# First attention layer: stacked score products, probabilities in the queries' place, value blocks last, and a separate order for the last batch

## The edit

The high and low queries of each pair of heads are stacked by DMA in the rows of one tile `QS0` (32 rows high, 32 low, 32 high), with the negated maxima in 20 more rows; the keys are stacked to match in `KS0` (high, high, low, and the table of ones). A score tile is then one product over 116 rows. The maxima go to the ten slots of `QS0` by one copy of ScalarE and three DMAs. The probabilities of a pair are written over its stacked queries, and the attention output over the first three of them; so all three value blocks of a half come after its ten score tiles. SyncE takes over the load of the keys, and the start's loads are issued in three parts. The last batch's second half has its own order, LAST, in which the column maxima of the second layer stand between the steps of its half s = 1.

```diff
-ATTEND0 = ([("sT", 0), ("sT", 1), ("sT", 2), ("sT", 3)], [("sT", 4), ("sT", 5), ("pv", 0)],
-           [("sT", 6), ("sT", 7)], [("sT", 8), ("sT", 9), ("pv", 1)], [("pv", 2)])
+ATTEND0 = ([("sT", 0), ("sT", 1), ("sT", 2), ("sT", 3)], [("sT", 4), ("sT", 5)], [("sT", 6), ("sT", 7)],
+           [("sT", 8), ("sT", 9)], [("pv", 0), ("pv", 1), ("pv", 2)])
+
+
+SEG = [slice(0, 32), slice(32, 64), slice(64, 96)]
+SHIFT = slice(96, 96 + H0)
+SPREAD = [1, 3, 6, PAIRS0]
...
+START = [("clear",), ("load_first", 0), ("keys", 0), ("store_keys",), ("load_first", 1), ("split_query",), ("split0", 0, 0), ("load0", 0),
+         ("blocks0", 0),
...
-STEADY = [("handover", 0, 1), ("load_x", 1, 0), ("load0", 1), ("blocks0", 1), ("project1", 0, 1, 0),
-          ("project1", 0, 1, 1), ("split0", 1, 0), ("project1", 0, 1, 2), ("naturals", 0, 1, 0),
+STEADY = [("handover", 0, 1), ("load_x", 1, 0), ("load0", 1), ("project1", 0, 1, 0),
+          ("project1", 0, 1, 1), ("split0", 1, 0), ("blocks0", 1), ("project1", 0, 1, 2), ("naturals", 0, 1, 0),
...
-          ("channel_values", 0, 11), ("channel_end", 0), ("tokens", 0), ("tokens_back", 0), ("maxima0", 1, 1, 2),
-          ("maxima0", 1, 1, 3), ("token_scores", 0), ("shift0", 1, 1), ("token_softmax", 0), ("attend0", 1, 1, 0),
+          ("channel_values", 0, 11), ("maxima0", 1, 1, 2), ("channel_end", 0), ("maxima0", 1, 1, 3), ("shift0", 1, 1),
+          ("tokens", 0), ("tokens_back", 0),
+          ("token_scores", 0), ("token_softmax", 0), ("attend0", 1, 1, 0),
           ("spread", 0), ("final", 0, 0), ("attend0", 1, 1, 1), ("final", 0, 1), ("project1", 1, 0, 0),
...
+LAST = [("handover", 1), ("project1", 1, 0), ("project1", 1, 1), ("project1", 1, 2), ("naturals", 1, 0), ("naturals", 1, 1),
+        ("naturals", 1, 2), ("naturals", 1, 3), ("maxima1", 1, 0), ("maxima1", 1, 1), ("maxima1", 1, 2), ("maxima1", 1, 3),
+        ("channel_maxima", 0), ("shift1", 1), ("channel_maxima", 1), ("scores1", 1, 0), ("channel_maxima", 2),
+        ("scores1", 1, 1), ("channel_maxima", 3), ("scores1", 1, 2), ("channel_maxima", 4), ("scores1", 1, 3),
+        ("channel_maxima", 5), ("values1", 1), ("channel_maxima", 6), ("reciprocals1", 1), ("channel_maxima", 7),
+        ("normalize1", 1), ("channel_maxima", 8), ("split_o1", 1), ("channel_maxima", 9), ("channel_maxima", 10),
+        ("output1", 1, 0), ("channel_maxima", 11), ("output1", 1, 1), ("channel_shift",), ("output1", 1, 2),
+        *(("channel_values", i) for i in range(12)), ("channel_end",), ("tokens",), ("tokens_back",), ("token_scores",),
+        ("token_softmax",), ("spread",), ("final", 0), ("final", 1)]
+TURN = [(name, *which) for name, ahead, *which in STEADY if ahead] + [(name, *which) for name, ahead, *which in STEADY if not ahead]
+FIRST_HALF = [(name, *which) for name, ahead, *which in STEADY if ahead]
...
+        R1.last = {n: i for i, n in enumerate(names_of(FIRST_HALF + LAST))}
...
+        KS0 = loaded("KS0_sb", "ones0", [P, PAIRS0, P])
...
-        KT0 = sb("KT0", [P, 2, 3, NK])
-        KB0H, KB0L = sb("KB0H_sb", [P, H0, NK], F32R), sb("KB0L_sb", [P, H0, NK], F32R)
+        nmaxT1 = sb("nmaxT1", [P, HALF], F32R)
+
+        KT0, KTS = sb("KT0", [P, 3, NK]), sb("KTS", [96, PAIRS0, NK])
+        mKS = sb("mKS", [96, 2])
+        nmaxT0 = sb("nmaxT0", [P, HALF], F32R)
+        KB0H = sb("KB0H_sb", [P, H0, NK], F32R)
+
+        QS0 = loaded("QS0", "P0", [P, PAIRS0, HALF])
+        P0 = home["P0"]
+        o0 = P0[:, 0:3]
         V0 = sb("V0_sb", [P, F])
         XH, XL = sb("XH", [P, 3, HALF], F32R), sb("XL", [P, 2, HALF], F32R)
         q0H, q0L = sb("q0H", [P, 3, HALF], F32R), sb("q0L", [P, 2, HALF], F32R)
-        o0 = sb("o0", [P, 3, HALF])
         nmax0 = sb("nmax0", [P, QT, H0])
-        P0 = sb("P0", [P, SLOTS, HALF])
...
-            for name, ahead, *which in STEADY:
-                if name in steps and not ahead:
+            R1.at = R1.last
+            for name, *which in LAST:
+                if name in steps:
                     steps[name](B - 1, *which)
+            R1.at = R1.turn
 
         def wait_last_half(ring, eng, b, s):
...
+            def store_keys():
+                sp.wait_ge(fill_read, KEY_FILLS)
+                for part in range(2):
+                    sp.dma_start(scr["KT"][0, :, part], kT[0][part][:].bitcast(F32)).then_inc(keys_stored, 16)
+
+            def load0(b):
+                if isinstance(b, int) and b == 0:
+                    sp.wait_ge(keys_stored, 2 * 16)
+                else:
+                    R0.wait_before(sp, b, 0)
+                    sp.dma_start(KT0[:], keys_of(b, 0)[:, 0]).then_inc(pack0_here, 16)
+                    sp.dma_start(V0[:], scratch("V0", b)).then_inc(pack0_here, 16)
+                for seg, part in zip(SEG, (0, 0, 1)):
+                    k = keys_of(b, 0)[:, part].rearrange("(j i) t k -> i t j k", j=GROUP)
+                    for t in range(3):
+                        n = len(pairs_of(t))
+                        sp.dma_start(KTS[seg, GROUP * t:GROUP * t + n], k[:, t, 0:n]).then_inc(pack0_here, 16)
+
+            def project0(b, s, t):
+
+                R0.wait_read(sp, b, "q", s, t)
+                for j, p in enumerate(pairs_of(t)):
+                    r = slice(32 * j, 32 * j + 32)
+                    lo = q0L[r, t] if t < 2 else q0H[64 + 32 * j:96 + 32 * j, t]
+                    for seg, x in zip(SEG, (q0H[r, t], lo, q0H[r, t])):
+                        sp.dma_start(QS0[seg, p].bitcast(F32), x.bitcast(F32)).then_inc(stack_here, 16)
+
+            def shift0(b, s):
+                sp.wait_ge(shift_ready, b * 2 + (s + 1))
+                for here_, i, j in zip(shift_here, SPREAD, SPREAD[1:]):
+                    sp.dma_start(QS0[SHIFT, i:j].bitcast(F32),
+                                 nmaxT0[SHIFT].bitcast(F32).unsqueeze(1).to_broadcast([H0, j - i, HALF]))\
+                        .then_inc(here_, 16)
...
+                    for i, seg in enumerate(SEG):
+                        nc.gpsimd.tensor_copy(mKS[seg], mKB0[seg, 2 * i:2 * i + 2]).then_inc(mask_ready, 1)
+                        pool.wait_ge(mask_ready, i + 1)
+                    hi = kT[0][0][:, 0].bitcast(F32)
                 else:
-                    pool.wait_ge(pack0_here, b * 32)
-                    hi, lo = KT0[:, 0], KT0[:, 1]
-                build(blocks0_ready, b, key_blocks(KB0H, hi, mKB0, tiles0) + key_blocks(KB0L, lo, mKB0, tiles0))
+                    hi = KT0
+                    pool.wait_ge(pack0_here, b * 16 * 11 + 9 * 16)
+                for i, (dst, x, y) in enumerate(key_blocks(KB0H, hi, mKB0, tiles0)):
+                    nc.gpsimd.tensor_tensor(dst, x, y, ALU.mult).then_inc(blocks0_ready, 1)
+                    pool.wait_ge(blocks0_ready, b * 4 + (i + 1))
+                if isinstance(b, int) and b == 0:
+                    pool.wait_ge(pack0_here, 9 * 16)
+                nc.gpsimd.tensor_tensor(KS0[0:96].rearrange("r p (h k) -> r p h k", h=2),
+                                        KTS[:].unsqueeze(2).to_broadcast([96, PAIRS0, 2, NK]),
+                                        mKS[:].unsqueeze(1).unsqueeze(3).to_broadcast([96, PAIRS0, 2, NK]), ALU.mult)\
+                    .then_inc(blocks0_ready, 1)
+                pool.wait_ge(blocks0_ready, b * 4 + 4)
...
                     act.wait_ge(cleared, 4)
                 R0.wait_full(act, b, "maxT", s)
-                R0.read(nc.scalar.copy(nmaxT0[0:H0], R0.bank("maxT", s)[0:H0]), "maxT", s)
+                nc.scalar.copy(nmaxT0[SHIFT], R0.bank("maxT", s)[SHIFT]).then_inc(shift_ready, 1)
+                R0.read(nc.scalar.copy(QS0[SHIFT, 0], R0.bank("maxT", s)[SHIFT]), "maxT", s)
 
             def attend0(b, s, part):
                 u = b * 2 + s
                 for what, i in ATTEND0[part]:
                     R0.wait_full(act, b, what, s, i)
                     if what == "pv":
+                        act.wait_ge(sums0_done, u * 4 + 1 + 1)
                         R0.read(nc.scalar.copy(o0[:, i], R0.bank("pv", s, i)[:]), "pv", s, i)
                     else:
-                        if i % GROUP == 0:
-
-                            act.wait_ge(sums0_done, u * 4 + (i // GROUP + 1))
-                        R0.read(nc.scalar.activation(P0[:, i % SLOTS], R0.bank("sT", s, i)[:], ACT.Exp, scale=SCALE0),
+                        if i == 0:
+
+                            act.wait_ge(sums0_done, u * 4 + 1)
+                        R0.read(nc.scalar.activation(P0[:, i], R0.bank("sT", s, i)[:], ACT.Exp, scale=SCALE0),
                                 "sT", s, i)
...
-                    last = nc.tensor.transpose(R0.bank("maxT", s)[0:H0, P * qt:P * qt + P], nmax0[:, qt], ident[:])
+                    last = nc.tensor.matmul(R0.bank("maxT", s)[SHIFT, P * qt:P * qt + P], nmax0[:, qt], ident[:],
+                                            start=True, stop=True)
                 R0.filled(last, "maxT", s)
...
+                    pe.wait_ge(stack_here, (u * 3 * PAIRS0 + 3 * PAIRS0) * 16)
```

(90 more changed lines are left out.)

31 lines of the change are left out of this document (14 added, 17 removed), and 4 rows, old and new, of the table START.

## The program it belongs to

```python
q = (x @ Wq).reshape(B, Sq, 20, 16).transpose(0, 2, 1, 3)
k = (ctx @ Wk).reshape(B, 64, 20, 16).transpose(0, 2, 1, 3)
v = (ctx @ Wv).reshape(B, 64, 20, 16).transpose(0, 2, 1, 3)
scores = jnp.einsum('bhqd,bhkd->bhqk', q, k) / 4.0
out = jnp.einsum('bhqk,bhkd->bhqd', softmax(scores), v)
x = merge(out) @ Wo + bo + x
# second layer
hs = _mha(x @ Wq, enc @ Wk, enc @ Wv)              # 8 heads, 60 context rows
ca_q1 = einsum('btc,th->bch', ca, Wq_ca)[:, indices, :]
ca_hs1 = _mha(ca_q1, x, x)                         # channels attend to the sequence
ca_hs2 = _mha(ca_hs1 @ Wq, ca @ Wk_ca, ca @ Wv_ca)
out = (hs + ca_hs2) @ Wout + b_out + x
```

## Where the time went without the edit

| | before |
|---|---|
| median of 3 runs | 765.54 us |
| the profiled execution | 765.18 us |
| its span | 763.3 us |
| TensorE busy | 678.1 us (89%), 4150 products |
| VectorE busy | 342.7 us (45%) |
| ScalarE busy | 271.6 us (36%) |
| GpSimd busy | 96.6 us (13%) |
| moved by DMA | 29.04 MB in 22445 packets |
| mean granted TensorE clock | 0.942 |

### One profiled run, no edit

One profiled execution on the slowest core, in us unless ns is written; L12 is line 12 of the kernel. 1 busy time (PEld: TensorE's weight loads), 2 busy tenths in 40 slices (PEclk: granted clock), 3 DMA queues, 4 the chain that ended last, 5 costly groups with the idle time before them and its releaser, 6 DMA issues.

```text
span 763.3 us, 11000 instructions
## 1 busy us (share of the span) xinstructions
PE 678.1 (89%) x4150; PEld 470.8 (62%) x4150; DVE 342.7 (45%) x606; ACT 271.6 (36%) x512; POOL 96.6 (13%) x89
## 2 busy tenths in 40 slices
PE   3998899999999898899999898899999898888795
PEld 2765666766656666575656666575657566565363
DVE  5624551737543424436543424346552434345603
ACT  1223334343145342342244343432244343332061
POOL 5502300230010011050010002050010003000000
PEclk9889899999989999999989999999989999998787
DMA  8743110010000031010000031010000030000002
GB/s 240 188 105 123 50 52 1 20 52 2 1 1 1 0 111 52 21 52 1 1 2 0 1 110 52 20 53 1 1 1 1 1 110 11 1 11 1 0 1 69
DMA packets 22445, 29.04 MB, mean 38 GB/s; under 512 B 10979, under 2 KB 14227, under 8 KB 22400
## 3 DMA queue, kind: packets, MB, share of 16 engines
q1 hardware_dynamic: 20816, 22.57, 10.5%
q0 software_dynamic: 1584, 5.80, 2.3%
HBM read 17.16 MB, written 9.60 MB: 35 GB/s over the span
## 4 chain that ended last, share of the span: by engine, by line
issue 50%; PE 27%; DVE 10%; POOL 8%; ACT 2%; DMA 2%; POOLq 0%; SPq 0%; DVEq 0%; ACTq 0%
PE bank L1045 18%; PE bank L991 2%; POOL XL L539 2%; PE bank L1273 2%; DVE cmax L926 1%; DMA loaded_Wq<-in_Wq 1%; POOL CAS_sb L506 1%; POOL KB0L_sb L506 1%; POOL KB0H_sb L506 1%; DVE nmax L883 1%; POOL XH L542 1%; DVE PO L902 1%; DVE o L846 1%; DVE nmax L817 1%; PE bank L1121 1%
## 5 line engine op out<-in xcount | busy, mean ns | idle before, releaser
L608 ACT ACTIVATE P<-bank 128x512 f32<-128x512 f32 x80 | 45.7, 596 | 114.4 <-PE bank L1126 80.7
L680 ACT ACTIVATE PO<-bank 128x384 f32<-128x384 f32 x128 | 54.5, 497 | 47.8 <-PE bank L1045 47.5
L926 DVE TENSOR_REDUCE cmax<-bank 128x1 f32<-128x512 f32 x96 | 59.6, 680 | 24.5 <-PE bank L1045 24.5
L1273 PE MATMUL bank<-PO,X1N_sb 128*64 128x192 f32 x512 | 58.3, 368 | 0.0
L817 DVE TENSOR_REDUCE nmax<-bank 128x8 f32<-128x512 f32 x64 | 40.4, 685 | 23.6 <-PE bank L1045 23.5
L1273 PEld LDWEIGHTS bank<-PO,X1N_sb 128*64 128x64 f32 x512 | 36.2, 151 | 16.6 <-issue 9.8
L1045 PE MATMUL bank<-nmaxT,ones_sb 128*128 128x512 f32 x112 | 45.4, 405 | 0.0
L1045 PE MATMUL bank<-GS_sb,CAS_sb 96*128 96x512 f32 x96 | 37.7, 465 | 5.2 <-DVE cmax L926 4.2
L863 DVE SCALAR_TENSOR_TENSOR X_sb<-bank,bo_sb,X_sb 128x512 f32<-128x512 f32 x24 | 17.8, 749 | 53.9 <-PE bank L1045 53.9
L1045 PE MATMUL bank<-CAS_sb,GS_sb 97*128 97x384 f32 x128 | 39.1, 408 | 3.0 <-DMA CAS_sb<-cmaxT 2.3
L1045 PE MATMUL bank<-PO,V_sb 128*128 128x512 f32 x80 | 37.2, 606 | 3.8 <-ACT PO L651 2.1
(11 more groups left out here) (171 smaller groups left out, 1341.5 us busy)
## 6 DMA issues: line engine op xcount, KB each, us to landing
X_sb<-in_xT POOLq DMA_DIRECT2D x6, 768.0 KB, 4.9
out_T<-x1T SPq DMA_DIRECT2D x8, 512.0 KB, 2.9
X_sb<-in_xT SPq DMA_DIRECT2D x2, 768.0 KB, 10.5
scratch_V<-early_V SPq DMA_DIRECT2D x1, 1280.0 KB, 6.8
V_sb<-scratch_V SPq DMA_DIRECT2D x4, 320.0 KB, 3.4
GS_sb<-q1H SPq DMA_DIRECT2D x16, 64.0 KB, 2.0
out_T<-x1T SPq DMA_DIRECT2D x8, 128.0 KB, 2.9
KT<-scratch_KT SPq DMA_DIRECT2D x4, 192.0 KB, 2.7
```

The source lines that it names most:

```text
L608: R0.read(nc.scalar.activation(P0[:, i % SLOTS], R0.bank("sT", s, i)[:], ACT.Exp, scale=SCALE0), "sT", s, i)
L680: R1.read(nc.scalar.activation(PCA[:, n % CSLOTS], R1.bank("csT", p, kt)[:, 0:PC], ACT.Exp, scale=SCALE1), "csT", p, kt)
L926: R1.read(nc.vector.tensor_reduce(cmax2[:, m, s:s + 1], R1.bank("cmax", m, s)[:], axis=AX.X, op=ALU.max), "cmax", m, s)
L1273: last = nc.tensor.matmul(sums1[64 * i:64 * i + 64, 0:C], X1N[:, kt, head:head + 64], PCA[:, n % CSLOTS, C * i:C * i + C], start=(kt == 0) ...
```

## On the chip

The edit saved 1.6% of the run time.

The changed kernel took 753.72 us in the median of four runs (750.46 to 757.07), beside 765.85 for the kernel before; the ratio is 0.9842, with a 95% interval of 0.9806 to 0.9877. It is 12 us faster, and 75 were forecast.

A forecast was written before the change was run, and what follows sets the result against it. TensorE was taken as the bound: 765.5 less 92 for removed score products gives 673, the last batch's new order 664, plus 24 given back and 3 in the start, 691; expected 690 us, 8 times in 10 between 672 and 710.

The forecast's parts named there:

- the start: Start: 30 small transfers issued behind loads that fill the queue lose 3 us more.
- The new order of the last batch: Last batch: its new order should hide about 9 us of waits, 673 to 664 us.
- the main term: First layer's scores: low keys 33.1, low queries 26.6, shift products 32.4; all 92.1 us come off TensorE.
- the 13.5 of the forecast: Start: SyncE issues 30 small transfers at about 0.45 us each, 13.5 us of issue.
- the stack is hidden: Later halves: the 13.5 us of issue pass behind the maxima and the other layer's work.
- The strongest way to the other side: Eight halves each wait some 13 us for the stack, shift rows cost 2 more each: 784 us; thought unlikely.
- 24 us in the three later batches: Three batches: 8 us given back in each, for exponentials, column maxima and token chain.
- ScalarE's exponentials: First-layer scores: ten take TensorE 4.2 us, but exponentials are 596 ns each; 3 us a batch given back.
- column maxima that lose their cover: Column maxima lose the scores and value products that covered them; 3 us a batch given back.
- the token chain: Token chain: its softmax has only 1.7 us of scores to hide behind; 2 us a batch given back.

## Review

### Why the prediction was wrong

The kernel got only 12 us faster because removing the 224 score products was worth 27 us and not 92, and the start, with its many small transfers and later loads, took 24 of the 27 back. The new order of the last batch gave 6 to 7.

**The step that failed first: the main term was sized by the wrong column.** The prediction took the 224 score products that vanish at their recorded busy time, 92 us. Matmuls overlap: in the timeline of the kernel before they start 0.233 us apart and are recorded as 0.40 us long, so at full clock TensorE could lose 52 us (55 with those that ran at half the clock). This is the first 40 us of the error. That the page said "a busy PE is not PE at its peak" was known, and not used. The kernel before with one product per score tile, and nothing else changed, settles it: the time fell from 764.49 to 737.45 us (ratio 0.9655, 0.9626 to 0.9684), where the recorded times would have given about 673.

**Of the 52 us, 27 came off.** The other 25 did not: with only the products gone the profiled span fell from 763.3 to 736.2 us. The idle time of TensorE rises from 85.2 to 92.1 us, 6.9 more; and its busy time falls by 34.0 us and not by 52, so the same products that are left keep it recorded as busy for 18 us longer. Two things in the traces can do that, and no run separates them.

The first is the clock. The time at which the granted clock is 0.5 (1.2 of 2.4 GHz) rises from 88.3 to 129.0 us. A stream of products takes about twice as long there: the eight products of a value block take 0.89 us before the change, where the granted clock is 1.00, and 1.71 after it, where the clock is 0.50 (start, duration; first before, then after):

```profile
373.40 1.07 PE L1121 MATMUL bank<-P,V_sb 128*32 128x512 f32 x8
374.29 1.06 PE L1126 MATMUL bank<-P,OH_sb 128*32 128x128 f32 x32
```

```profile
386.60 1.94 PE L1194 MATMUL bank<-loaded_P,V_sb 128*32 128x512 f32 x8
388.31 1.93 PE L1199 MATMUL bank<-loaded_P,OH_sb 128*32 128x128 f32 x32
```

If TensorE had been streaming all the time, 40.7 us more at half the clock would cost 20 us, an estimate; with the 6.9 of idle that is 27, against the 25 that are missing.

The second is VectorE's pace. Where VectorE sets it, a slower TensorE costs nothing. One pass of the changed kernel shows both, from the first score tile of the third batch to its normalization (columns: length, then PE, PEld, DVE, ACT, POOL busy with counts, granted clock, DMA share, GB/s); first before, then after:

```profile
360.94:390.00 29.06, 27.07 (x200) 18.00 (x200) 16.55 (x27) 10.28 (x18) 2.02 (x1) 1.00 0.00 1
```

```profile
365.84:395.00 29.16, 25.83 (x165) 15.36 (x167) 16.46 (x27) 10.35 (x18) 3.61 (x2) 0.82 0.05 11
```

TensorE runs 35 products fewer and the pass takes the same 29 us, at a clock of 0.82 instead of 1.00, with 1.3 us more of idle time; VectorE has the same 16.5 us of work. Ahead of its fall TensorE had waited 1.38 us for ScalarE between score tiles. VectorE's column reductions in this pass (start, duration, idle before), again before and after:

```profile
371.84 1.27 DVE L926 TENSOR_REDUCE cmax<-bank 128x1 f32<-128x512 f32 x2
375.81 3.68 DVE L926 TENSOR_REDUCE cmax<-bank 128x1 f32<-128x512 f32 x6 [2.69 <-PE bank L1045]
380.39 2.48 DVE L926 TENSOR_REDUCE cmax<-bank 128x1 f32<-128x512 f32 x4 [0.90 <-PE bank L1045]
385.36 2.48 DVE L926 TENSOR_REDUCE cmax<-bank 128x1 f32<-128x512 f32 x4 [2.49 <-PE bank L1045]
```

```profile
377.64 7.25 DVE L1003 TENSOR_REDUCE cmax<-bank 128x1 f32<-128x512 f32 x12
385.13 2.48 DVE L1003 TENSOR_REDUCE cmax<-bank 128x1 f32<-128x512 f32 x4 [0.24 <-PE bank L1121]
```

Before, VectorE stood idle for 6.1 us between them, waiting for TensorE, which had score products to run in between. Now it runs through with 0.24 us of idle, and these 10 us can't be shorter however fast TensorE is. Issuing 56 of TensorE's column products twice there cost nothing (750.86 us against 753.72). How the 25 us divide between VectorE's pace and the clock stays open: no run held the clock by itself, and why it fell was not settled.

**The start gave nearly all of the rest back.** The prediction put 3 us on it. Up to the first layer's third projection the kernel with only the products gone takes 144.9 us and the changed one 168.8: 23.9 us. It is no accident of one execution: in the five traces with the 30 transfers this start takes 168.4 to 171.0 us, in the two of the kernel before with all its products 158.2 and 158.3. In the loop the two agree within 0.6 to 2.2 us a stretch.

Half of it is SyncE's issue. The stack of a half is 30 transfers, issued in 19 us and not in the 13.5 of the forecast (0.63 us each, where 0.45 had been read from the loads); in the first batch there is too little work to hide them, and the row maxima's transfers and the later loads stand behind them in SyncE's order. In one half of that batch TensorE waits 5.96 us for the stack and 2.11 us for the shift rows; in the other it waits 6.83 us for exponentials that ScalarE holds back until a late load is in (ScalarE waited 13.00 us for that). With the same bytes in nine transfers, which leaves out the queries of most pairs, the kernel took 737.27 us instead of 753.72 and its start 156.9 instead of 168.8.

The other 12 us of the start were not taken apart by a run. The traces place 8.6 of them ahead of the second projection (87.1 us with nine transfers, 78.5 with only the products gone), where the keys are stored and reloaded and the last loads are issued from 46 us on (49 with 30 transfers) instead of by 21. About half of the 12 is idle time of TensorE (31.1 against 25.4 us in the start); in the rest it is recorded as busy, at a clock of 0.89 instead of 0.95.

**What the prediction had right.** In the loop the stack is hidden, as forecast: after the start TensorE never waits for it, and 0.6 us in all for the shift rows. The strongest way to the other side, a stack that is late in every half, happened in the first batch alone. The new order of the last batch was put at 9 us; with the loop's order put back the kernel took 760.05 us, so it is worth 6 to 7.

**What came out by luck.** The prediction gave back 24 us in the three later batches: 3 a batch for ScalarE's exponentials, 3 for column maxima that lose their cover, 2 for the token chain. The three later stretches give back 26: in each 56 products of 0.233 us, 13 us, are gone, 39 in all, and they got only 12.9 us shorter (5.9, 3.2 and 3.8). But only 2.8 us of that is more idle time of TensorE (42.0 before, 44.8 after); the rest is TensorE recorded as busy for longer, at clocks of 0.93, 0.91 and 0.90 instead of 0.96, which the forecast did not have. TensorE does wait 6.2 us for the exponentials after the start, against a forecast of 9; for the column maxima it waits 5.0 us in all, against 5.6 before. Halving VectorE's column reductions takes 17 us off the changed kernel, but also 16 us off the kernel before (749.64 against 765.53), so it had its price already, and what the change added to it is within some 5 us. With the value blocks put back between the score tiles the time was 754.95 us: their place makes no difference that these runs can show.

Put together, in the forecast's own terms, between the two profiled executions:

| | forecast | measured |
|---|---|---|
| 224 score products leave TensorE | -92 us | -52 us |
| given back in the three later batches | +24 us | +26 us |
| lost in the start | +3 us | +24 us |
| new order of the last batch | -9 us | -6 us |
| sum | -74 us | -8 us |

The medians are 12 us apart; the profiled execution of the changed kernel was its slowest.

### What to carry to other kernels

Size a removed matmul by the distance between starts in the timeline (here 0.233 us for 512 columns, recorded as 0.40), and then expect part of it to come back where another engine sets the pace, or in a lower granted clock: of 52 us here 27 came off. Count the transfers that replace it by the issuing queue's time for each in the place with the least other work, the first batch: 30 issues of 0.6 us were hidden everywhere in the loop, and with nine in their place the start was 12 us shorter. Fewer transfers do not save in proportion: the nine took 9.7 us to issue, the 30 took 19. And when an edit speeds up the changed kernel, make the same edit in the one before: half reductions gave 17 us after and 16 before, so the 17 alone said nothing about the change.

### What was not expected of the hardware

- A transfer of 64 KB from SBUF to SBUF takes SyncE 0.59 to 0.65 us to issue when they come in a row, against 0.43 for most of the loads at the start. The nine wider ones, of 128 to 256 KB, took 0.62 to 1.45 us.
- Putting a transpose as a plain float32 matmul, to land at other rows, doubles its records: by the lines of the two traces, 32 products of 273 ns (median) become 64 of the same length.

```profile
L1090 PE MATMUL bank<-ident_sb,nmax x32: 271/273/417, 39.4 to 608.8; 128*20 128x128 f32 x32
```

```profile
L1164 PE MATMUL bank<-ident_sb,nmax x64: 272/273/421, 41.1 to 607.9; 128*20 128x128 f32 x64
```

- 56 more products of 512 columns among VectorE's column reductions, 13 us by their distance at full clock, cost nothing: 750.86 us with them, 753.72 without.
